# One register load for the list entries of four pairs, and source numbers in a ring of their own

### What does this kernel compute?

```python
h = relu(layernorm(x));  xl, xr = h @ Wl + bl, h @ Wr + br
m = leaky_relu(xl[src] + xr[dst] + edge_attr @ We, 0.2)
alpha = segment_softmax(m @ att, dst)
x = x + batchnorm(gelu(h + segment_sum(alpha * xl[src], dst) + bias))
h = relu(layernorm(x))
em = relu(layernorm(concat([h[src], h[dst]]) @ msg_w + msg_b)) * edge_weight
messages = segment_sum(em, dst) / count(dst)
h_new = relu(layernorm(concat([h, messages]) @ upd_w + upd_b))
x = x + gate * h_new + (1 - gate) * h          # gate = sigmoid(h @ gate_w + gate_b)
```

### Which lines change?

The list shrinks from four to two numbers an entry (chunk, window). SyncE reads the entries that a turn of four pairs needs in one multi-register load at its head and takes each slot's chunk and window from registers. The source numbers get their own tile `idx`, ring of semaphores and DMA, which goes out first in the slot, once the gather of the pair before has landed; GpSimd waits for that ring. The record keeps destinations and weights and is loaded in the second loop only. There VectorE makes the node numbers ahead of the relative destinations and uses them for both. In the diff, lines that only follow from this (changed columns, the lists' copies) are left out.

```diff
@@ -141,8 +141,9 @@
         bn_s = sb("bn_s", [P, 4])
 
 
-        pair_info = sb("pair_info", [P, 2, 4], I32)
-        rec = sb("rec", [P, U, 3 * T])
+        pair_info = sb("pair_info", [P, 2, 2], I32)
+        idx = sb("idx", [P, U, T], I32)
+        rec = sb("rec", [P, U, 2 * T])
         node_id = sb("node_id", [P, 2])
         rel = sb("rel", [P, 2, T])
         nlocs = sb("nlocs", [P, 2, NB])
...
@@ -280,6 +281,7 @@
 
         class Pairs:
 
+            idx = [sem(f"idx_{u}") for u in range(U)]
             rec = [sem(f"rec_{u}") for u in range(U)]
             dst = [sem(f"dst_{u}") for u in range(2)]
             win = [sem(f"win_{u}") for u in range(2)]
@@ -396,11 +398,16 @@
             return nc.values_load(ap, engines=[eng.engine], min_val=0, max_val=top,
                                   skip_runtime_bounds_check_because="the list is built within these bounds")
 
-        def load_rec(eng, s, k, u):
-
-            c = value(eng, pair_list[bass.ds(k, 1), 0:1], NCH)
-            eng.dma_start(rec[:, u, :].rearrange("p (f t) -> p f t", f=3),
-                          rec_rows[bass.ds(c, 1), :, :].rearrange("a f (p t) -> p (a f) t", t=T)).then_inc(s.rec[u], 16)
+        def chunk_of(eng, k):
+            return value(eng, pair_list[bass.ds(k, 1), 0:1], NCH)
+
+        def load_rec(eng, s, c, u):
+
+            eng.dma_start(rec[:, u, :].rearrange("p (f t) -> p f t", f=2),
+                          rec_rows[bass.ds(c, 1), 1:3, :].rearrange("a f (p t) -> p (a f) t", t=T)).then_inc(s.rec[u], 16)
+
+        def load_idx(eng, s, c, u):
+            eng.dma_start(idx[:, u, :], rec_rows[bass.ds(c, 1), 0, :].bitcast(I32).rearrange("a (p t) -> p (a t)", t=T)).then_inc(s.idx[u], 16)
 
         def pair_count(eng):
 
...
@@ -490,17 +497,23 @@
                 return nc.s_assert_within(c, 0, NCH, skip_runtime_bounds_check_because="the list counts the chunks"), b
 
             def load_dst(s, k, v, c):
-                sp.dma_start(pair_info[:, v, :], pair_list[bass.ds(k, 1), :].to_broadcast([P, 4])).then_inc(s.dst[v], 16)
+                sp.dma_start(pair_info[:, v, :], pair_list[bass.ds(k, 1), :].to_broadcast([P, 2])).then_inc(s.dst[v], 16)
                 sp.dma_start(dstb[:, v, :], dst_perm[bass.ds(c, 1), :].to_broadcast([P, CH])).then_inc(s.dst[v], 16)
 
             def load_window(n, s, v, b):
                 sp.dma_start(dwin[:, v, :], dst_table[n][bass.ds(b, P), :]).then_inc(s.win[v], 16)
 
-            def load_pair(n, s, k, v):
-                c, b = pair_of(k)
-                load_dst(s, k, v, c)
-                load_window(n, s, v, b)
-                return c
+            listed = pair_list.rearrange("(a k) f -> a (k f)", a=1)
+
+            def pairs_of(k, count):
+
+                settle(sp)
+                _, found = nc.values_load_multi_w_load_instructions(
+                    listed[:, bass.ds(k * 2, count * 2)], engines=[sp.engine], min_val=0, max_val=N,
+                    skip_runtime_bounds_check_because="the list is built within these bounds")
+                chunks = [nc.s_assert_within(c, 0, NCH, skip_runtime_bounds_check_because="the list counts the chunks")
+                          for c in found[0::2]]
+                return list(zip(chunks, found[1::2]))
 
             def load_ew(c, v):
                 sp.dma_start(oht[W:P, v, :], ew_perm[bass.ds(c, 1), :, :].rearrange("a s e -> (a s) e")).then_inc(gat.ew[v], 16)
@@ -515,28 +528,34 @@
 
                 back = 2 - n
 
-                def slot(k, u, end):
+                def slot(k, u, end, near):
                     v = u % 2
                     w = (u - back) % 2
+                    if there(k, -3, end):
+                        if type(k) is not int or k >= 1:
+                            x = (u - 1) % U
+                            for e, (t0, t1) in enumerate(BLK):
+                                sp.wait_ge(s.xg[x][e], turns(s, k - 1, x, U, 16 * (t1 - t0), last))
+                                settle(sp)
+                        load_idx(sp, s, near(3)[0], (u + 3) % U)
                     if n == 0 and type(k) is int and k == 2:
 
                         sp.wait_ge(s_zero0, NQ * 16)
                     if there(k, back, end):
 
-                        b = value(sp, pair_list[bass.ds(k - back, 1), 1:2], N)
+                        b = near(-back)[1]
                         if there(k, back + 1, end):
                             sp.wait_ge(s.kept[1 - w], turns(s, k - back - 1, 1 - w, 2, 16, last))
                             settle(sp)
                         sp.dma_start(st_in[:, w, 0:width(n)], state_rows(n, b, P)).then_inc(s.st[w], 16)
                         if n == 1:
                             sp.dma_start(fac_in[:, w:w + 1], factor_rows[bass.ds(b, P), :]).then_inc(s_fac[w], 16)
-                    if there(k, -3, end):
+                    if n == 1 and there(k, -3, end):
                         ge(sp, s.m, nth(k - 1, NB))
                         settle(sp)
-                        if n == 1:
-                            ge(sp, s.pm, 2 * k)
-                            settle(sp)
-                        load_rec(sp, s, k + 3, (u + 3) % U)
+                        ge(sp, s.pm, 2 * k)
+                        settle(sp)
+                        load_rec(sp, s, near(3)[0], (u + 3) % U)
                     if there(k, -2, end):
                         sp.wait_ge(s.oh, k + 1)
                         settle(sp)
@@ -547,7 +566,9 @@
                         else:
                             sp.wait_ge(s.rel, k + 1)
                         settle(sp)
-                        c = load_pair(n, s, k + 2, v)
+                        c, to = near(2)
+                        load_dst(s, k + 2, v, c)
+                        load_window(n, s, v, to)
                         if n == 0:
                             sp.wait_ge(s.m, nth(k + 1, 0))
                             settle(sp)
@@ -557,7 +578,16 @@
                         settle(sp)
                         sp.dma_start(state_rows(n, b, W), st_out[0:W, w, 0:width(n)]).then_inc(s.kept[w], 16)
 
-                all_pairs(sp, slot, last, back)
+                found = pairs_of(0, U + 3)
+                for k in range(U):
+                    slot(k, k, None, lambda d: found[k + d])
+                with sp.Fori(U, last, U) as k:
+                    found = pairs_of(k - back, U + 3 + back)
+                    for u in range(U):
+                        slot(k + u, u, None, lambda d: found[u + d + back])
+                found = pairs_of(last - back, U + back)
+                for u in range(U + back):
+                    slot(last + u, u % U, u - U, lambda d: found[u + d + back])
 
             def first_destinations(n, s):
                 firsts = []
...
@@ -682,7 +714,7 @@
                 settle(pool)
                 pool.dma_start(rec_rows[c0:c1, 1, :], dst_f[c0:c1, :]).then_inc(s_rec, 16)
             def gather_pair(n, s, k, u):
-                pool.wait_ge(s.rec[u], turns(s, k, u, U, 16, last))
+                pool.wait_ge(s.idx[u], turns(s, k, u, U, 16, last))
                 table = (a["x"], x1_rows)[n] if type(k) is int and k == 0 else src_table[n]
                 for b, (t0, t1) in enumerate(BLK):
                     if type(k) is not int or k >= U:
@@ -694,7 +726,7 @@
                     for t in range(t0, t1):
                         pool.indirect_dma_start(
                             out=xg[:, u, t * P:(t + 1) * P], out_offset=None, in_=table[:, :],
-                            in_offset=bass.IndirectOffsetOnAxis(ap=rec[:, u, t:t + 1].bitcast(I32), axis=0),
+                            in_offset=bass.IndirectOffsetOnAxis(ap=idx[:, u, t:t + 1], axis=0),
                         ).then_inc(s.xg[u][b], 16)
 
             last = 0
@@ -1126,7 +1158,7 @@
             act.wait_ge(s_rec, 6 * 16)
             act.wait_ge(s_list, 16)
             for k in range(1, 3):
-                load_rec(act, gat, k, k)
+                load_idx(act, gat, chunk_of(act, k), k)
             raw_deviations(0)
             raw_norm(0, 0)
             for b in range(NB):
...
@@ -1543,11 +1573,17 @@
             m_bank, logit_bank = banks[0:2], banks[2:4]
             sum_bank = [banks[6], banks[7]]
 
-            def one_hot(s, k, u):
+            def nodes_of(s, k, u):
 
                 v = u % 2
                 dve.wait_ge(s.dst[v], turns(s, k, v, 2, 32, last))
-                dve.tensor_tensor(node_id[:, v:v + 1], iota_p[:, :], pair_info[:, v, 2:3].bitcast(F32), ALU.add).then_inc(s.id, 1)
+                dve.tensor_tensor(node_id[:, v:v + 1], iota_p[:, :], pair_info[:, v, 1:2], ALU.add).then_inc(s.id, 1)
+
+            def one_hot(s, k, u):
+
+                v = u % 2
+                if s is gat:
+                    nodes_of(s, k, u)
                 dve.wait_ge(s.id, k + 1)
                 ge(dve, s.m, nth(k - 2, NB))
                 if s is gat:
@@ -1743,10 +1779,11 @@
             def msg_relative(k, u):
 
```

(33 more changed lines are left out.)

### Where does the old version spend its time?

One profiled execution on the slowest core, in us unless ns is written; L12 is line 12 of the kernel. 1 busy time (PEld: TensorE's weight loads), 2 busy tenths in 40 slices (PEclk: granted clock), 3 DMA queues, 4 the chain that ended last, 5 costly groups with the idle time before them and its releaser, 6 DMA issues.

```text
span 3067.5 us, 45012 instructions
## 1 busy us (share of the span) xinstructions
PE 1865.8 (61%) x10001; PEld 1375.0 (45%) x10064; DVE 1533.6 (50%) x5042; ACT 1032.7 (34%) x3847; POOL 1615.8 (53%) x1709
## 2 busy tenths in 40 slices
PE   5466666666766666666646555555655555555565
PEld 4244454454544444544534444434444444444444
DVE  6444444444444444456545445445445445445456
ACT  5233333333333333335323333223323333323235
POOL 5565666665655656640435545545555555555530
PEclk8688988989888888897867777777777777777778
DMA  7322322332322223325412222222222222222213
GB/s 209 115 70 74 75 73 74 76 75 69 77 75 74 72 72 76 75 62 139 121 43 71 66 61 70 65 60 64 68 63 68 65 62 67 66 62 69 65 51 88
DMA packets 222657, 233.58 MB, mean 76 GB/s; under 512 B 116266, under 2 KB 166332, under 8 KB 222533
## 3 DMA queue, kind: packets, MB, share of 16 engines
q0 software_dynamic: 55168, 114.83, 15.5%
q1 hardware_dynamic: 165958, 117.37, 13.9%
q10 hardware_dynamic: 1472, 0.73, 0.1%
HBM read 196.29 MB, written 36.46 MB: 76 GB/s over the span
## 4 chain that ended last, share of the span: by engine, by line
PE 27%; another core or an unknown queue 27%; issue 22%; DVE 11%; ACT 9%; DMA 1%; SPq 1%; ACTq 1%; DVEq 0%
PE psum L961 5%; PE psum L943 5%; PE psum L948 4%; PE psum L870 3%; DVE room L1759 3%; ACT room L1184 2%; PE psum L835 2%; PE psum L842 2%; ACT room L1175 2%; PE psum L852 2%; DVE room L1769 2%; DVE room L1783 2%; ACT room L1234 1%; PE psum L860 1%
## 5 line engine op out<-in xcount | busy, mean ns | idle before, releaser
L695 POOL DMA_INDIRECT room<-src_table,rec x1638 | 1563.0, 954 | 1221.2 <-issue 450.3
L1234 ACT ACTIVATE room<-psum 128x128 f32<-128x128 f32 x832 | 219.5, 275 | 959.6 <-DVE room L1769 834.3
L1769 DVE TENSOR_TENSOR room<-psum,msg_g 128x384 f32<-128x384 f32 (+1 forms) x256 | 150.2, 587 | 704.7 <-remote 553.9
L870 PE MATMUL psum<-room 128*125 128x128 f32 x1664 | 283.2, 316 | 340.0 <-ACT room L1184 289.0
L961 PE MATMUL psum<-room 128*125 128x128 f32 x1664 | 353.1, 359 | 206.4 <-issue 179.9
L1583 DVE TENSOR_TENSOR room<-psum,room 128x384 f32<-128x384 f32 (+1 forms) x256 | 151.2, 591 | 615.5 <-ACT room L1166 498.3
L943 PE MATMUL psum<-room,ident 128*128 128x384 f32 (+1 forms) x512 | 327.4, 730 | 203.2 <-issue 178.4
L961 PEld LDWEIGHTS psum<-room 128*125 128x125 f32 x1664 | 302.4, 260 | 258.1 <-issue 226.7
L870 PEld LDWEIGHTS psum<-room 128*125 128x125 f32 x1664 | 238.7, 217 | 380.9 <-ACT room L1184 316.6
L1166 ACT ACTIVATE room<-psum 128x384 f32<-128x384 f32 (+1 forms) x256 | 132.0, 515 | 801.3 <-remote 563.4
L948 PE MATMUL psum<-room 125*128 125x128 bf16 x2496 | 271.8, 265 | 193.1 <-issue 192.7
(11 more groups left out here) (223 smaller groups left out, 2233.4 us busy)
## 6 DMA issues: line engine op xcount, KB each, us to landing
room<-dst_perm SPq DMA_DIRECT2D x128, 416.0 KB
room<-src_table,rec POOLq DMA_INDIRECT x1638
room<-dst_table SPq DMA_DIRECT2D x128, 64.0 KB
src_table<-rows SPq DMA_DIRECT2D x24, 224.0 KB
dst_table<-rows SPq DMA_DIRECT2D x24, 224.0 KB
st_in<-state SPq DMA_DIRECT2D x64, 65.5 KB
st_in<-state SPq DMA_DIRECT2D x64, 64.0 KB
state<-st_out SPq DMA_DIRECT2D x64, 64.0 KB
```

What stands on the lines that cost most here:

```text
L695: pool.indirect_dma_start(out=xg[:, u, t * P:(t + 1) * P], out_offset=None, in_=table[:, :], in_offset=bass.IndirectOffsetOnAxis(ap=rec[:, ...
L870: i = nc.tensor.matmul(sum_bank[u % 2][0:W, 0:D], prob[:, c, t - t0, 0:W], xg[:, u, t * P:(t + 1) * P], start=(t == 0), stop=(t == T - 1), ...
L1234: i = nc.scalar.activation(sq[:, j * P:(j + 1) * P], msg_bank[b][:, j * P:(j + 1) * P], ACT.Square, accum_out=var_e[:, c, j:j + 1])
```

### How long did it take before?

| | |
|---|---|
| median of 3 runs | 3058.37 us (3056.35 to 3073.59) |
| profiled execution | 3069.35 us, span 3067.5 us |
| PE / PEld busy | 61% / 45% |
| DVE busy | 50% |
| ACT busy | 34% |
| POOL busy | 53% |
| mean granted TensorE clock | 0.791 of full speed |
| chain that ended last | PE 27%, another core or an unknown queue 27%, issue 22%, DVE 11%, ACT 9% |

### Faster or slower?

Slower: a run takes 8.5% more time than it did.

The changed kernel takes 3321.7 us (median of 10 runs, 3303.2 to 3344.1) where the kernel before takes 3062.5 us in the same comparison. The ratio is 1.085, with a 95% interval of 1.081 to 1.089.

What follows compares the result with a forecast made beforehand. No plain SyncE row bounds it: VectorE waits for message blocks (318.0 us in 800), GpSimd for record loads (165.8 us). From 3058 us, 45 us gained in the second loop, nothing in the first: 3015 us predicted, range 2900 to 3095.

Steps and rivals of the forecast that it cites:

- SyncE has about 5.5 us a pair less to do: SyncE's message-loop slots: three short reads, 7.8 us a pair, go; one 9 us read per four-pair turn comes.
- the one read of a turn at 9 us: Head of a four-pair turn on SyncE: one read of 16 or 18 entries, 2.5 + 17 x 0.4 = 9 us.
- the 0.4 us that was assumed: SyncE's read at a turn's head: assumed cost of each further list entry after the first, 0.4 us.
- Gathers run ahead by more than a pair: Message loops: gathers lead the matmuls by over a pair, so little of SyncE's 5.5 us reaches the end.
- About 0.7 us a pair in the second loop, 45 us: Second loop: gain expected to reach the end, about 0.7 us for each of 64 pairs, 45 us.
- GpSimd's wait for source numbers was expected to go: Second loop: GpSimd's wait for the load holding source numbers, about 7 us a time, should mostly go.
- Nothing in the first: First loop: none of the 5.5 us a pair that SyncE saves was expected to reach the end.
- The rival named there: Turn's head: read delays state load some 4 us in 32 turns, 3186 us at worst; slower by over 1%: 0.18.

### Why was the prediction wrong?

**Main cause.** The short register reads that the change takes out of the slots were holding the gathers apart. Without them SyncE sends the source numbers of the next pair out while GpSimd still gathers for the last one, and gathers crowd together, in part 26 on end (33 us), while the other engines nearly stand still. What they did not get done beside the gathers they do in longer pauses. Gathers took 1014 us of the second loop before and 1017 us after, the pauses between them 443 and 672 us, and that is the whole loss. The kernel before with only the turn's read put in took 3300.8 us against 3044.7; with the short reads added to that again, each kind used, it took 3059.1 against 3041.3; and the changed kernel with only the gathers held apart, by a wait on GpSimd for three of the four message blocks of the pair three before, took 2992.1 against 3050.2, with 357 us of pauses. How many pairs run on end is not the measure by itself: the turn's read alone has 25 stretches of 26 gathers and the whole change 14, at nearly the same time.

**"SyncE has about 5.5 us a pair less to do": the sum was right for the second loop, its sign for the time was not.** The prediction took three short reads out of a pair and put the one read of a turn at 9 us. In the second loop the read takes nearly that: it lies in 9.9 us between the store and the next DMA. Its register loads took this, in the trace of the changed kernel (ns: least, median, greatest, both loops):

```profile
L511 SPq TENSOR_LOAD <-pair_list x32: 1282/3005/7014, 89.7 to 3166.8; - x32
```

The greatest are those of the second loop's turns, 16 numbers in 6.4 to 7.0 us, which is 0.40 to 0.44 us each beside the 0.4 us that was assumed. But ahead of that loop 14 numbers took 2.5 us, 0.18 us each, and in the turns of the first loop 18 numbers took 1.3 to 2.9 us by their records, so there the read is far cheaper than the 9 us; why, the trace does not say. The Trainium skill, "Runtime: NRT & Kernel Launch", section "Instruction fetch mechanics", gives about 0.2 us for each register of such a load, bulk loads too; the load ahead of the second loop agrees, and the turns of that loop take twice that. SyncE did get its time back. What was missed is that this time had a use: it was a brake on the gathers. The rows of waits show the brake only as GpSimd's wait for source numbers, 165.8 us, which the prediction took for time to be won.

**"Gathers run ahead by more than a pair", so their time matters little: the step that failed.** The forecast asked only when gathered rows land, and by that they are early. What counts is what else runs meanwhile. In the changed kernel TensorE's records show 60 matmuls in 10 us without gathers, and 20 in 25 us of gathers, where VectorE and ScalarE ran nothing. It is so in the kernel before as well: VectorE started 107 message blocks in its 1014 us of gathers and the other 149 in the 477 us of pauses and of the loop's end, three times as fast (in part by the loop's own order, since a pause ends when messages are done). With nine of each pair's thirteen gathers left out in the second loop, and every instruction of the other engines kept, a pair of that loop took 13.4 us and not 22.3, and the kernel 2475.6 us. A part of that is the time of the gathers themselves, which is 16.2 us for thirteen. The signs stood in the trace of before, where these lines lie at the end of gathers that run from 2212.5 to 2228.6 us:

```profile
2225.94 0.22 PE L948 MATMUL psum<-room 125*128 125x128 bf16 x1 [2.40 <-issue]
2228.75 0.37 PE L961 MATMUL psum<-room 128*125 128x128 f32 x1 [2.59 <-issue]
...
2225.20 0.70 SPq L532 DMA_DIRECT2D fac_in<-factor_rows  x1
```

Single matmuls stand 2.4 and 2.6 us behind the last one with no wait between them, and an issue takes SyncE 0.70 us.

**"About 0.7 us a pair in the second loop, 45 us": wrong in sign.** GpSimd's wait for source numbers was expected to go. It grew, from 165.8 us to 317.8 us in 800 us. The reading that fits is that after a crowded stretch the others have to catch up before SyncE comes to ask for the next numbers. A pair of the second loop went from 22.3 to 26.4 us.

**"Nothing in the first": right.** The first loop took 1299 us before and 1293 us after. Its gathers come in sixes and sevens with pauses of about 2.2 us, both before and after; they don't crowd. That this is why the loop is spared was not tested.

**The rival named there (the turn's read makes the state load late, 3186 us at worst): the right side, for another reason.** In the first loop this does happen. SyncE's queue of the changed kernel, over a turn's head (start, us):

```profile
992.18 0.02 SPq L579 DMA_DIRECT2D state<-st_out  x1
...
1002.26 0.02 SPq L410 DMA_DIRECT2D idx<-rec_rows  x1
...
1005.11 0.00 SPq L550 DMA_DIRECT2D st_in<-state  x1
```

The state load goes out 12.9 us behind the store, where it was 6.0 us, and that loop is not longer for it. The register load itself took only 2.7 us of this, not 9. With both kinds of read in the kernel before, the kernel took 0.3% longer, within the noise, though SyncE still stood for 4.8 to 6.4 us a turn of the second loop.

**The new ring and its place.** Source numbers in their own tile, first in the slot, with the short reads kept: 3038.8 us against 3044.7, no difference. With the turn's read in, the same DMA beside the record's took 3203.6 us, 4.5% over the kernel before and not 8.5%. So the place matters once the brake is off, in a way that the runs don't resolve.

**What stays open.** Which resource gathers and the other engines' instructions share. In the slow stretch the records of TensorE and of SyncE both stand about 0.7 us or a multiple of it apart, and a block recorded at 2303.4 us reached VectorE at 2335.45 us, so either the work or the signals between engines may be held up; whether the recording of instructions takes part is not shown either. It is hardly the bandwidth of the DMA engines, which were 23% busy in the slow stretch. The Trainium skill, "SBUF — State Buffer", section "SBUF: two separate sides", states that among the engines only the port pair shared by VectorE and GpSimd causes contention and that TensorE never waits for anyone. The runs here don't say whether the ports are involved at all, as SyncE's register operations, which touch no tile, slowed as well. How a short read acts, by its own time or by what it makes the queue wait for, is not separated. Nor do the runs separate, in the held kernel, the crowding of two pairs from the moment at which one pair's gathers start.

### What carries over to other kernels?

Slow instructions on a queue that nobody waits for can still be a brake that spaces out something costly. Before shortening such a queue, ask what it will start earlier, and whether the other engines run at full pace beside that. Where the spacing is wanted, write it down as a wait on the work that should go first: here such a wait made the changed kernel 10% faster, and 2% faster than the kernel before, while the reads had done it by accident. And when an engine's own time is fixed, as that of the gathers is here, add up its pauses: they show where the loss lies.

### What did the runs show of the hardware that was not expected?

- Indirect gathers on GpSimd, 0.94 us each and 1.25 us apart, slow the other engines severely. In the kernel before, VectorE started a message block every 9.5 us while gathers ran and every 3.2 us otherwise. In one stretch of 26 in the changed kernel TensorE's records went from 6 to 0.8 matmuls a microsecond, and SyncE's cheap instructions went from 0.33 us or less to 0.70 us, many with as much between them. Leaving out nine of thirteen gathers a pair was worth 569 us of 3045, of which a part is the gathers' own time.
- A register load of 16 numbers from the device's memory by SyncE took 6.4 to 7.0 us in the second loop, besides 1.0 us for the pointer, but 14 numbers took 2.5 us ahead of that loop; one number took 0.6 us at the median.
- A matmul's record can stand far ahead of the time at which the engine that waits for it starts, when gathers run between them: 32 us in one case, with VectorE waiting for nothing else. The profile puts such a wait down to a "remote" release.
- The mean granted TensorE clock fell from 0.791 to 0.756. It goes with the slow stretches, and with the gathers thinned it was 0.853. After 16 us without a matmul record, the two 512-column matmuls of a block took 2.07 us at 2284.8 us at a granted clock of 0.50, the level of 1.2 GHz, and 1.10 us at 2298.4 us at 1.00, that of 2.4 GHz.
- A register load whose values nobody uses was not in the built program: a sixteen-number read added at the head of each turn left no record at its line, and the time was 3049.0 us against 3050.2. A read added as a cost has to have its values used.
